# Maximum-block pairs ahead of the third score in attention steps that carry a small product

### What does this kernel compute?

```python
# layer a: b = 8 images, S = 1024 pixels, 8 heads of 16
scores = jnp.einsum('bhqd,bhkd->bhqk', qh, kh) / math.sqrt(hd)
probs = jax.nn.softmax(scores, axis=-1)
standard_out = jnp.einsum('bhqk,bhkd->bhqd', probs, vh)
...
# two more heads of 64 on the gated image
sc = jnp.einsum('bqd,bkd->bqk', qm, km) / math.sqrt(qm.shape[-1])
parts.append(jnp.einsum('bqk,bkd->bqd', jax.nn.softmax(sc, axis=-1), vm))
...
# layer b: the tokens of the result, 8 heads of 16
dots = jnp.einsum('bhqd,bhkd->bhqk', q, k) * SCALE
attn = jax.nn.softmax(dots, axis=-1)
out = jnp.einsum('bhqk,bhkd->bhqd', attn, v)
...
# then the experts: 8 of them, the best two for each token
```

### What was edited?

In a step that carries a small product both pairs are multiplied after the values and ahead of the third score. In a step without one, the pairs stay behind the fourth score. Nothing else moves; all products, their banks and their waits stay as they are.

```diff
                 elif a == 0 and n == 0 and experts:
                     weigh_last_values()
+                early = len(pairs) if names else 0
+                for i, (f, d) in enumerate(pairs):
+                    if i < early:
+                        max_pair(a, n, i, f, d, run)
                 if run:
                     scores(a, n, 2)
                     scores(a, n, 3)
                 for i, (f, d) in enumerate(pairs):
-                    max_pair(a, n, i, f, d, run)
+                    if i >= early:
+                        max_pair(a, n, i, f, d, run)
                 for name in names:
                     small_product(name)
```

### What does the profiler show before the change?

The page is one execution under the profiler, slowest core; times in us unless marked ns, Lnnn a source line. Parts: engine busy times, 40 slices in busy tenths (PEclk is TensorE's granted clock), DMA queues, the critical chain, the costliest instruction groups (busy, mean ns, idle before and its releaser), DMA issues. The chain is left out here.

```text
span 2970.4 us, 42343 instructions
## 1 busy us (share of the span) xinstructions
PE 2556.4 (86%) x15054; PEld 1022.6 (34%) x15061; DVE 2078.9 (70%) x3120; ACT 1768.4 (60%) x3510; POOL 659.0 (22%) x611
## 2 busy tenths in 40 slices
PE   3796789989899899998899888998999988998844
PEld 1122122362225422263223622254222622235234
DVE  4756879578875878668795788758786687857520
ACT  1562567557675576556675576655775566755713
POOL 4000032006120240203320151202402043202123
PEclk9997899999999999999999999999999999999967
DMA  4002230274014630154202740145301642037034
GB/s 115 4 1 46 39 52 10 75 200 81 13 36 134 135 72 1 58 188 82 49 14 87 192 84 1 58 134 113 72 1 58 200 82 38 16 100 180 12 103 137
DMA packets 171978, 228.25 MB, mean 77 GB/s; under 512 B 29680, under 2 KB 101520, under 8 KB 171664
## 3 DMA queue, kind: packets, MB, share of 16 engines
q1 hardware_dynamic: 163600, 208.90, 28.6%
q0 software_dynamic: 8192, 16.79, 1.9%
HBM read 173.39 MB, written 51.31 MB: 76 GB/s over the span
## 5 line engine op out<-in xcount | busy, mean ns | idle before, releaser
L1441 DVE TENSOR_REDUCE blockmax<-ps 128x2 f32<-128x1024 f32 x1152 | 1353.9, 1220 | 295.5 <-PE ps L787 231.7
L1250 ACT ACTIVATE prob<-ps 128x512 f32<-128x512 f32 x2048 | 1113.5, 597 | 550.9 <-PE ps L964 543.7
L964 PE MATMUL ps<-qs,ks 99*128 99x512 bf16 x2048 | 663.2, 395 | 59.5 <-ACT prob L1250 17.0
L964 PEld LDWEIGHTS ps<-qs,ks 99*128 99x128 bf16 x2048 | 176.3, 99 | 678.0 <-ACT prob L1250 578.9
L624 POOL TENSOR_TENSOR rs<-vn,vec 128x1 f32<-128x1 f32 (+1 forms) x40 | 40.2, 1005 | 1483.8 <-DVE vn L1386 1052.8
L1300 ACT ACTIVATE prob<-ps,b1t 128x128 f32<-128x128 f32 x736 | 209.8, 368 | 162.8 <-PE ps L1080 162.8
L980 PE MATMUL ps<-prob,va_b 128*32 128x512 f32 x1984 | 278.5, 634 | 1.9 <-ACT oatt L1242 1.9
L980 PE MATMUL ps<-prob,va_a 128*32 128x512 f32 x2048 | 276.4, 612 | 1.7 <-ACT oatt L1242 1.7
L1278 ACT ACTIVATE prob<-ps 128x1024 f32<-128x1024 f32 x128 | 130.1, 1023 | 160.1 <-PE ps L1037 92.5
L675 POOL DMA_INDIRECT x_dram<-ta,slot_u x128 | 124.6, 973 | 302.5 <-DVE slot_u L1661 265.9
L1033 PE MATMUL ps<-routed,km 64*128 64x512 f32 x512 | 144.5, 641 | 12.6 <-DMA mrow<-maxrow 12.6
(11 more groups left out here) (247 smaller groups left out, 3199.9 us busy)
## 6 DMA issues: line engine op xcount, KB each, us to landing
parts_dram<-parts SPq DMA_DIRECT2D x32, 768.0 KB, 4.9
ks<-parts_dram SPq DMA_DIRECT2D x192, 128.0 KB, 4.4
qs<-parts_dram SPq DMA_DIRECT2D x384, 64.0 KB, 4.4
shared<-in_w SPq DMA_DIRECT2D x96, 256.0 KB, 3.2
prob<-in_w SPq DMA_DIRECT2D x96, 256.0 KB, 3.2
routed<-in_w SPq DMA_DIRECT2D x80, 256.0 KB, 3.4
xe<-in_w SPq DMA_DIRECT2D x48, 256.0 KB, 3.6
oatt<-in_w SPq DMA_DIRECT2D x48, 256.0 KB, 3.2
```

The source lines that it names most:

```text
L964: pe.matmul(ps[:, SC + h % 2, :], ks[:, slot_of(a, g), h, t * P:(t + 1) * P], qs[:, slot_of(a, g), q, h, :], start=True, stop=True).then_i ...
L1250: act.activation(prob[:, n % 3, h, :], ps[:, SC + h % 2, :], ACT.Exp, scale=HD ** -0.5).then_inc(exp_done[a], 1)
L1441: dve.tensor_reduce(cells, banks, AX.X, ALU.max).then_inc(blocks_used[f], 1)
```

### How fast was the old version?

| | before |
|---|---|
| time, median of 3 runs | 2969.62 us (2964.26 to 2969.83) |
| span of the profiled execution | 2970.4 us |
| mean granted TensorE clock | 0.957 |
| TensorE (PE) busy | 2556.4 us, 86% |
| VectorE (DVE) busy | 2078.9 us, 70% |
| ScalarE (ACT) busy | 1768.4 us, 60% |
| the pairs' reductions on VectorE (L1441) | 1353.9 us, 1152 of 1220 ns |
| the exponentials of the scores on ScalarE (L1250) | 1113.5 us, 2048 of 597 ns |

### What was predicted before the run?

TensorE was taken to work nearly without a gap in attention steps. Turns 2.7 plus transposes 2.0 gave 4.7 us an image, 38 us over eight; a third to a quarter counted, about 10 us: 2979 us, range 2960 to 2998.

### Faster or slower?

Slower: a run takes 0.84% more time than it did.

The changed kernel takes 2995.23 us (median of 4 runs, 2991.82 to 3005.08) against 2969.72 us for the kernel before on the same chip: a ratio of 1.0084, 95% interval 1.0068 to 1.0101, so about 25 us slower. The profiled execution spans 2990.3 us at a granted clock of 0.956, before 2970.4 us at 0.957, so the two traces differ by 20 us.

The account below looks back on a forecast made before the run.

Parts of the forecast that it names:

- The floor of a short step: Steps with pairs moved: at least 0.40 + 1.88 = 2.28 us from the third score's present place to the next values.
- Projections cost nothing: Steps with a projection: 2.63 us over that stretch now, so the product covers the exponentials and nothing is lost.
- The turns: Steps with a turn: 1.89 us now, would lose 0.39 us each; about seven an image, 2.7 us.
- The share that VectorE hides: Short steps: VectorE's backlog is the limit in many, so only a third to a quarter of 38 us counts, about 10.
- Transposes: Steps with transposes: an estimated 0.2 us lost per set, about ten sets an image, 2.0 us.
- VectorE's head start: Reductions can begin half a microsecond earlier, so some pairs find banks free; TensorE waits 6.5 us for them in nearly one image.
- The prediction's way to a faster kernel: Earlier reductions save some 2 us an image, projections hide all later exponentials: about 2955 us; chance of faster 0.23.
- A rival that holds in single steps: Ahead of the third score, a pair whose banks are not yet reduced also holds up two scores; no chance given.

### Why was the prediction right in direction and too small in size?

**Main cause of the outcome.** The change made the kernel 25 us slower (2969.7 to 2995.2 us) because, in steps whose small product (what TensorE does behind the fourth score) is short, the next scores now wait for exponentials. The slot of the pairs (the products of maximum blocks that the change moves) used to lie between the fourth score and the next step and covered the exponentials of the third and fourth score. Ahead of the third score it delays them and covers nothing. Scores waited idle for exponentials for 36.2 us instead of 17.0 us, and the second score of a step followed the first 44.9 us later in sum over all steps (193.1 against 148.2 us); waits of the pairs for VectorE fell, from 71.2 to 55.2 us. Three measurements show the cause. With the pairs moved only in steps with a short product the kernel is 30 us slower (ratio 1.0103), with them moved only in steps with a projection or another long product it is unchanged (0.9999). With the reductions on VectorE cut to half their columns in both orders, the loss does not vanish but is 42 us. With the exponentials cut to half their columns in both orders, scores wait for them equally long (6.5 us) and no loss is left in the total (2938.6 against 2949.5 us); in part that is because projections then gain 3.0 us an image, while turns (transposes of a unit of maxima) still lose 2.1 us.

**The floor of a short step: right.** The prediction read from a step without a product that 1.88 us pass from the third score to the next values whatever TensorE has to do, and added the pairs' slot, at 0.40 us. The slot measures 0.33 us, and 0.54 us for the wider heads' pairs, in whose step the turn was read. In the trace after, steps with transposes stand at one figure, 3.21 us from first score to first score, wherever nothing else disturbs them. That is the 2.88 us of a step without product and 0.33 us for the pairs. In the turn's step in which VectorE plays no part (the second turn of the first layer, step 13 counted from 0) the first to third score went from 1.53 to 2.13 us, and the third to the next first score stayed at 1.08 us, although the pairs had left that stretch: the wait for the exponential fills their place. Of the 0.60 us, 0.33 us are the pairs' slot; in the rest the second score waits for the last exponential of the step ahead, and the values start 0.81 us after the first score instead of 0.53 us.

**Projections cost nothing: right in sum.** The prediction had them cover the exponentials. Three of the steps with a projection kept their 3.56 us, others changed by -0.45 to +0.31 us, and with the pairs moved only in steps with a long product the time did not change.

**The turns: right in sum, in part by luck.** The prediction had seven turns at 0.39 us, 2.7 us an image; the traces show 2.9 us. They are not alike: the second and third turn of the first layer lost 0.60 and 0.57 us, the first one only 0.12 us, since VectorE's backlog hid the rest (0.60 us with halved reductions). The first turn of the second layer lost 1.04 us, two thirds of it for another reason (below), and one lost nothing, since its small product waited for VectorE in both orders.

**The share that VectorE hides: wrong, and here the size was lost.** The prediction summed 38 us (4.7 us an image) and then kept only a third to a quarter, 10 us, on the ground that VectorE's backlog would have made TensorE wait there anyway. Measured were 25 us, two thirds, and so 2995 us where 2979 us had been predicted. The step that failed was this discount, spread over all the short steps alike. The turns gave 2.9 us an image, 23 us over eight images, with nothing taken off in sum. Transposes were hidden in part: 13 sets, where the prediction counted about ten, lost 1.0 us of the 2.0 predicted, and 2.7 us once the reductions were halved. The six steps with other products, which the sum left out, lost 0.8 us more. Steps with transposes behind a VectorE backlog even became shorter: 3.41 to 3.21 us for the third set of transposes of the first layer's outputs, where the kernel with halved reductions shows 2.88 to 3.21 us. The 42 us with halved reductions fit this: without the backlog a loss of the size of the full 38 us comes out. It is no exact match, since there the steps with other products and those without one lose too (2.0 and 1.3 us an image), and the profiled execution of that changed order was the slowest of its four.

**VectorE's head start: there, but small.** Pairs waited 16 us less for their banks (71.2 to 55.2 us), and the steps without a product became 1.0 us an image shorter. The prediction's way to a faster kernel, 2 us an image given back with all the exponentials covered, needed the exponentials to be covered, and in the short steps they are not. With them halved the changed order came out 11 us below the other at the median, a gain that is not shown and that came from the projections.

**A rival that holds in single steps.** A pair that waits for VectorE ahead of the third score does hold up the scores. The timeline of the changed kernel, the step with the transposes of the first attention output (step 9 of the first layer, counted from 0):

```profile
1159.24 0.39 PE L787 MATMUL ps<-parts 32*128 32x512 bf16 x2
1160.05 0.39 PE L787 MATMUL ps<-parts 32*128 32x512 bf16 x2 [0.43 <-DVE blockmax L1446]
1160.38 0.60 PE L964 MATMUL ps<-qs,ks 99*128 99x512 bf16 x2
...
1160.80 2.22 ACT L1255 ACTIVATE prob<-ps 128x512 f32<-128x512 f32 x4 [1.73 <-PE ps L964]
```

The second pair waits 0.43 us for VectorE, no longer runs beside the first, and ScalarE idles 1.73 us. This step went from 3.52 to 4.11 us; with halved reductions it changed by 0.05 us only, with halved exponentials still by 0.39 us. The first turn of the second layer is of the same kind: 1.04 us longer in the mean, 0.74 us with halved exponentials, 0.33 us with halved reductions. But a later step gives it back: the step with the second statistics, two steps on, went from 4.71 to 4.19 us in the mean. Over the kernel the long reductions make the loss smaller (25 against 42 us), so this is not the main cause.

### What carries over to other kernels?

Work that stands behind the last link of a chain (score, exponential, next score into the same bank) is its cover, and work ahead of the link is delay. Before moving work from one side to the other, compare the chain's latency in a step that has nothing else in it (here 1.88 us) with what is left to cover it, step kind by step kind. A discount for another engine's backlog is to be taken only in the steps whose own rows show that engine as the limit. And a wait can hide in busy time: look at the duration of a merged row of pipelined matmuls (0.60 or 0.88 us for two scores) as well as at the idle column.

### What did the runs show of the hardware that was not expected?

- A step with a projection can become 0.2 us shorter in the new order. In the first key projection of the wider heads it went from 3.35 to 3.15 us in most images. The pairs' slot is the same, 0.32 us behind the fourth score and 0.33 us behind the values. But the third and fourth score take 0.44 us up to the projection instead of 0.54 us up to the pairs, and from the projection to the next score 0.86 us pass instead of 0.97 us. Why these two are shorter was not tried.
- The three projections after it do not gain: 3.56 us in both orders. Their weights wait until ScalarE has read the shared bank of the projection before, which it does behind exponentials (start, duration, first before, then after):

```profile
1175.91 0.30 PEld L830 LDWEIGHTS ps<-xh,wt 128*128 128x128 f32 x2 [0.43 <-ACT shared L1167]
```

```profile
1184.56 0.30 PEld L830 LDWEIGHTS ps<-xh,wt 128*128 128x128 f32 x2 [0.57 <-ACT shared L1172]
```

With the exponentials halved these three steps too went from 3.35 to 3.15 us.
- Four products of two pairs, each on a quarter of the rows, run in 0.39 us together, and VectorE needs 2.36 us to reduce them. The Trainium skill (TensorEngine Tiling (Array Packing), PSUM Bottleneck) says that "Tiling speeds up TensorE but not PSUM evacuation"; the trace agrees, and halving the reductions alone was worth 153 us, six times the effect of the change.
